# TensorE's two register loops, each with twice the work in a pass

## The chip, the cores and the metric

The program runs on one core of one Trainium2 chip. The metric is the device time of one execution in microseconds. Engines are named as in the profile: PE is TensorE's matmuls, PEld its weight loads (both come from one stream of instructions), DVE is VectorE, ACT ScalarE, POOL GpSimd, SP SyncE.

## The reference, cut to what matters

Four stages follow one another: a Sinkhorn scaling of 128 batches of 32 x 128 values, a mixture of experts beside a GRU, an attention layer over 128 batches of 32 tokens with 16 heads of width 8, and a second mixture of experts. The change touches the first and the third.

```python
# scaling: 31 rounds, K is (batch, 32, 128)
v_new = c_ / jnp.maximum(jnp.einsum('bnm,bnk->bmk', K, u), EPS)
u_new = r_ / jnp.maximum(jnp.einsum('bnm,bmk->bnk', K, v_new), EPS)
# attention
attn = jax.nn.softmax(jnp.einsum('bhnd,bhmd->bhnm', q, k) * (1.0 / np.sqrt(DK)), axis=-1)
y = jnp.einsum('bhnm,bhmd->bhnd', attn, v)
```

## The kernel before

Each engine has its own program; engines meet only at semaphores. No planner orders the two stretches concerned: the order is written out by hand.

**Scaling** (`sinkhorn`, L62). The 128 batches are two halves of 64. One round of TensorE is, for both halves, `to_columns` (L211, K times u: 16 matmuls a half), `turn` (L219, a transpose by matmul: 4 a half) and `to_rows` (L225, K transposed times v: 64 a half). Each of these float32 matmuls is two loads and two matmuls in TensorE's stream, so a round is 336 loads and 336 matmuls. VectorE clamps and inverts between them (`clamp` L283, `invert` L287, `rows` L294) and writes the next u into `u_pad` at L301, one half after the other. TensorE's rounds are a register loop of 31 passes (L235). Its waits are for a count that depends on the round: `u_ready[h]` ahead of `to_columns(h)`, `v_den[h]` ahead of `turn(h)`, `v_ready[h]` ahead of `to_rows(h, part)`. SyncE loads the weights of the next stage (L133 to L142, `x_nt` among them) once `u_mm[1]` has reached 2, so when TensorE has ended its second round.

**Attention** (`attend_and_route`, L1179). The 128 batches are 16 chunks of 8. `body(c, k, i)` (L1408) is TensorE's work beside chunk c: `scores` of c, the turned probabilities of c-1 (`turn`), `project` and `values` of c+1, the output of c-2 (`turn_output`, `project_output`) and `mix` of c-1; in even chunks also `rank`, which places tokens of earlier chunks. k is the buffer, i counts pairs of chunks. Chunks 0, 1, 14 and 15 are written out; chunks 2 to 13 are a register loop of six passes, two chunks a pass (L1433). `past(c, n)` (L1318) is true for any chunk in a register, so that the waits in the loop are all there. The other engines have these chunks written out, without a register loop.

The stream of TensorE as compiled holds 6,788 instructions without labels: the scaling loop's pass is 679 of them, the attention loop's 886 (854 loads and matmuls, 32 for TensorE's sequencer: register arithmetic, waits, the branch).

Of the kernel before, what the change touches and what calls it, by code (L numbers as in the profile page):

```python
# [16 lines left out]
MU, TOL, EPS, ITERS = 0.1, 1e-9, 1e-12, 31  # L17
# [44 lines left out]
def sinkhorn(nc, io, consts, K, KT, u_last, v_last, early, x_n):  # L62
# [6 lines left out]
    with ExitStack() as ctx:  # L69
# [51 lines left out]
        with nc.Block() as block:  # L121

            @block.sync
            def _(sp):
                sp.dma_start(r_t[:], io["r_t"]).then_inc(s["cr_in"], 16)
                sp.dma_start(c_t[:], io["cond_s"]).then_inc(s["cr_in"], 16)
                for c in range(LOADS):
                    sp.dma_start(Kv[:, c * GL:(c + 1) * GL, :], xv[:, c * GL:(c + 1) * GL, :]).then_inc(x_in[c], 16)
                for c in range(LOADS):
                    sp.dma_start(KT[:, c * W:(c + 1) * W], io["x_t"][:, c * W:(c + 1) * W]).then_inc(xt_in[c], 16)  # L130

                sp.wait_ge(u_mm[1], 2)
                sp.dma_start(early.wx[:], io["gru_wx"].rearrange("(g p) d -> p g d", p=P)).then_inc(early.gru_in, 16)  # L133
                sp.dma_start(early.wh[:], io["gru_wh"].rearrange("(g p) d -> p g d", p=P)).then_inc(early.gru_in, 16)
                sp.dma_start(early.wp[:], io["gru_wp"]).then_inc(early.gru_in, 16)
                sp.dma_start(early.bias[:], io["gru_b"]).then_inc(early.gru_in, 16)
                sp.dma_start(early.h_in[:], io["cond_t"]).then_inc(early.gru_in, 16)
                sp.dma_start(early.up[:], io["up0_t"]).then_inc(early.ffn_in, 16)
                sp.dma_start(early.down[:], io["down0_t"].rearrange("(j p) d -> p j d", p=P)).then_inc(early.ffn_in, 16)
                sp.dma_start(x_n[:], io["x_nt"]).then_inc(early.ffn_in, 16)  # L140
                sp.dma_start(early.gate_w[:], io["gate_w0_t"]).then_inc(early.gate_in, 16)
                sp.dma_start(early.gate_b[:], io["gate_b0"].broadcast_to([P, 8])).then_inc(early.gate_in, 16)  # L142
# [61 lines left out]
            @block.tensor  # L204
            def _(pe):
                mm = nc.tensor.matmul
                pe.wait_ge(s["made"], 15)
                pe.wait_ge(s["ksums"], LOADS)
                mm(ps_s[:, 0:G], same_batch[:], ksum[:], start=True, stop=True).then_inc(s["sums_mm"], 1)

                def to_columns(h):  # L211
                    for i4 in range(TI):
                        for j in range(TJ):
                            g = h * HG + j * TI + i4
                            last = mm(ps_v[h][32 * j:32 * j + 32, 0:D], u_pad[:, h, j, 32 * i4:32 * i4 + 32], K[:, g * D:(g + 1) * D],  # L215
                                      start=i4 == 0, stop=i4 == TI - 1)
                    last.then_inc(v_mm[h], 1)

                def turn(h):  # L219
                    for q in range(4):  # L220
                        last = mm(ps_t[h][32 * q:32 * q + 32, 0:HBT], den_v[:, h, 32 * q:32 * q + 32],
                                  pick[:].rearrange("p j i -> p (j i)"), start=True, stop=True)
                    last.then_inc(t_mm[h], 1)

                def to_rows(h, part):  # L225
                    for g in range(part * HG // 2, (part + 1) * HG // 2):
                        for q in range(BG):
                            b = h * HBT + g * BG + q
                            k = g * BG + q
                            last = mm(rows_u[h][32 * q:32 * q + 32, g, :], KT[:, b * N:(b + 1) * N],  # L230
                                      v_cur[:, h, k:k + 1].broadcast_to([P, WIDE]), start=True, stop=True)
                    if part == 1:
                        last.then_inc(u_mm[h], 1)

                with nc.tensor.Fori(0, ITERS) as i:  # L235
                    for h in range(HALVES):
                        pe.wait_ge(u_ready[h], i + 1)
                        to_columns(h)
                    for h in range(HALVES):
                        pe.wait_ge(v_den[h], i + 1)  # L240
                        turn(h)
                    for h in range(HALVES):
                        pe.wait_ge(v_ready[h], i * 2 + 1)
                        pe.wait_ge(s["kt_scaled"], 2 * h + 2)
                        to_rows(h, 0)
                        pe.wait_ge(v_ready[h], i * 2 + 2)
                        to_rows(h, 1)

            @block.vector
            def _(dve):  # L250
# [928 lines left out]
def attend_and_route(nc, io, consts, xn_t, rows, late, setup, tables, sorted_x):  # L1179
# [4 lines left out]
    NC = B // CB  # L1184
# [16 lines left out]
    with ExitStack() as ctx:  # L1201
# [60 lines left out]
        with nc.Block() as block:  # L1262
# [52 lines left out]
            def _(pe):  # L1315
                mm = nc.tensor.matmul

                def past(c, n):  # L1318
                    return not isinstance(c, int) or c >= n

                def project(c, k):
                    pe.wait_ge(x_in, c + 1)
                    if past(c, 1):
                        pe.wait_ge(qk_out, c)
                    mm(ps_qk[:, 0, :], w_qkv[:, 0, :], xs[:, k], start=True, stop=True)
                    mm(ps_qk[:, 1, :], w_qkv[:, 1, :], xs[:, k], start=True, stop=True).then_inc(qk_mm, 1)
# [12 lines left out]
                def scores(c):  # L1339
                    pe.wait_ge(qk_out, c + 1)  # L1340
                    if past(c, 1):
                        pe.wait_ge(sub_done, c)
                    pe.sem_inc(scoring, 1)
                    for n in range(CB * R):
                        g, q, r = n // 16, (n + n // 4) % 4, n % 4
                        b = g * BG + q
                        band = slice(32 * r, 32 * r + 32)
                        last = mm(ps_s[32 * q:32 * q + 32, r, g * P:(g + 1) * P], qs[band, b, :],
                                  km[band, b].rearrange("p j n -> p (j n)"), start=True, stop=True)
                    last.then_inc(s_mm, 1)  # L1350
# [26 lines left out]
                def turn_output(c, k):  # L1377
                    pe.wait_ge(on_done, c + 1)
                    if past(c, 1):
                        pe.wait_ge(ot_out, c)  # L1380
                    if not isinstance(c, int) or c + 3 <= NC:
                        pe.wait_ge(v_read, c + 3)
                    for g in range(GR):
                        last = nc.tensor.transpose(ps_ot[:, g * P:(g + 1) * P], on[:, k, g * P:(g + 1) * P], ident[:])
                    last.then_inc(ot_mm, 1)
# [11 lines left out]
                def rank(i):  # L1397
                    pe.wait_ge(hot_done, i)
                    pe.wait_ge(carried, i)
                    pe.wait_ge(slots_done, i)  # L1400
                    mm(ranked, ident[:], carry[:, None, :].broadcast_to([P, PAIR + 1, E]), start=True, stop=False)
                    mm(ranked[:, 0:PAIR, :], before[:], hot[:], start=False, stop=False)
                    for t in range(PAIR):
                        last = mm(ranked[:, t + 1:PAIR + 1, :], every[:], hot[:, t, None, :].broadcast_to([P, PAIR - t, E]),
                                  start=False, stop=t == PAIR - 1)
                    last.then_inc(r_mm, 1)

                def body(c, k, i):  # L1408
                    if k == 0 and past(c, 2):
                        pe.wait_ge(sub_done, c)  # L1410
                        rank(i)
                    if k == 1 and past(c, 3):
                        pe.wait_ge(slots_done, i + 1)
                    scores(c)
                    if past(c, 2):
                        turn_output(c - 2, k)
                    if past(c, 1):
                        turn(c - 1, 1 - k)
                    if not isinstance(c, int) or c + 1 < NC:
                        project(c + 1, 1 - k)  # L1420
                        values(c + 1, 1 - k)
                    if past(c, 2):
                        project_output(c - 2, k)
                    if past(c, 1):
                        mix(c - 1, 1 - k)
# [4 lines left out]
                values(0, 0)  # L1430
                body(0, 0, 0)
                body(1, 1, 0)
                with nc.tensor.Fori(1, NC // 2 - 1) as i:  # L1433
                    body(i * 2, 0, i)
                    body(i * 2 + 1, 1, i)
                body(NC - 2, 0, NC // 2 - 1)
                body(NC - 1, 1, NC // 2 - 1)
                turn(NC - 1, 1)
# [473 lines left out]
```

## Time and profile before

| what | value |
|---|---|
| median of 3 runs | 595.06 us (594.9 to 595.75) |
| the profiled execution's own time | 594.51 us |
| its span, first to last instruction | 592.8 us |
| PE busy | 497.4 us, 84% of the span |
| mean granted TensorE clock | 0.958 |
| scaling loop, 31 rounds | 15.3 to 183.9 us of the span |
| attention loop, 6 passes | 395.8 to 468.5 us of the span |

The rows below give times in microseconds from the span's start. A timeline merges equal instructions: start, length, engine, line, operation, count, and in brackets how long the engine had been idle and what ended that. "issue" there means that no semaphore explains the idle time.

### The profile page before, as it was taken

The numbers are of one execution on the slowest core, as the hardware profiler recorded it, in microseconds if no ns is written. First come the engines' busy times: TensorE is split into PE (matmuls) and PEld (weight loads), VectorE is DVE, ScalarE is ACT, GpSimd is POOL, SyncE is SP. The second block draws the span as 40 slices with busy tenths as digits, with TensorE's granted clock in tenths as the row PEclk, the third lists the DMA queues.
The fourth block names the chain that finished last, engine by engine and source line by source line (L and its number), as shares of the span: only waits on it lengthen the run. The fifth ranks groups of instructions, "written<-read, shape, count | busy, mean of one in ns | idle before, by whom it ended". The sixth has DMA issues, their size and how long they took to land. (4 is left out here: it accounts for less than half of the span.)

```text
span 592.8 us, 35596 instructions
## 1 busy us (share of the span) xinstructions
PE 497.4 (84%) x15374; PEld 409.5 (69%) x15374; DVE 361.5 (61%) x1231; ACT 282.6 (48%) x691; POOL 137.7 (23%) x250
## 2 busy tenths in 40 slices
PE   0798989889896999899999769778999960699994
PEld 0688888888885654566666559566777740699994
DVE  4755555555556666656666447556999986355552
ACT  5221222221221694355555334576887831577772
POOL 2111111111110000000000021043476775155553
PEclk9999999999998999999999988799999995699998
DMA  8060000000000017594230002000011122233430
GB/s 273 18 231 0 0 0 0 0 0 0 0 0 2 0 33 153 127 329 79 72 90 0 2 1 77 2 3 3 0 53 42 39 87 85 78 107 101 116 102 16
DMA packets 22655, 34.38 MB, mean 58 GB/s; under 512 B 3617, under 2 KB 15910, under 8 KB 22217
## 3 DMA queue, kind: packets, MB, share of 16 engines
q1 hardware_dynamic: 19824, 27.23, 16.7%
q0 software_dynamic: 2784, 6.56, 3.1%
q8 instruction: 26, 0.43, 0.3%
q14 instruction: 21, 0.16, 0.1%
HBM read 25.98 MB, written 8.26 MB: 58 GB/s over the span
## 5 line engine op out<-in xcount | busy, mean ns | idle before, releaser
L230 PE MATMUL ps_u<-v_cur,buf_b 128*32 128x32 f32 x7936 | 77.8, 197 | 2.1 <-DVE v_cur L292 1.3
L230 PEld LDWEIGHTS ps_u<-v_cur,buf_b 128*32 128x32 f32 x7936 | 74.1, 109 | 5.7 <-DVE v_cur L292 1.7
L215 PE MATMUL ps_v<-buf_a,u_pad 128*32 128x128 f32 x1984 | 61.9, 278 | 7.3 <-issue 6.1
L215 PEld LDWEIGHTS ps_v<-buf_a,u_pad 128*32 128x32 f32 x1984 | 53.5, 111 | 10.9 <-issue 9.3
L583 PE MATMUL ps_h<-buf_c,up 128*128 128x512 f32 x96 | 50.9, 627 | 0.4 <-DVE buf_c L781 0.2
L1717 POOL DMA_INDIRECT out<-yb,token_i x39 | 38.4, 986 | 49.0 <-DVE resid L1819 47.9
L195 ACT ACTIVATE over<-u_diff 128x32 f32<-128x32 f32 x31 | 7.1, 230 | 88.9 <-POOL u_diff L175 88.9
L179 POOL TENSOR_TENSOR u_hist<-inv_u,r_sum 128x16 f32 x62 | 13.7, 221 | 136.5 <-DVE inv_u L299 136.5
L1740 PE MATMUL m_h<-xT,w_near 128*128 128x128 f32 x312 | 42.9, 282 | 0.0
L1750 PE MATMUL m_y<-w,hid_t 128*128 x312 | 41.3, 275 | 0.1
L1740 PEld LDWEIGHTS m_h<-xT,w_near 128*128 128x128 f32 x312 | 39.5, 199 | 0.2 <-ACT xT L1780 0.2
L285 DVE TENSOR_SCALAR den_v<-ps_v 128x128 f32<-128x128 f32 x62 | 18.1, 291 | 35.1 <-PE ps_v L215 35.1
L1280 POOL TENSOR_TENSOR vb<-vn,row_mask 128x1024 f32<-128x1024 f32 x16 | 30.3, 1892 | 37.5 <-DVE var L1568 22.3
L956 POOL MEMSET eps<- 128x1 f32 x1 | 0.1, 98 | 166.8 <-POOLq L516 166.8
L1750 PEld LDWEIGHTS m_y<-w,hid_t 128*128 128x128 f32 x312 | 38.0, 192 | 0.3 <-issue 0.3
L1835 DVE TENSOR_TENSOR yb<-m_y,resid 128x128 f32<-128x128 f32 x39 | 11.4, 292 | 38.1 <-PE m_y L1750 38.1
L1273 POOL DMA_INDIRECT sorted_x<-rows,slot_i x32 | 31.7, 990 | 11.4 <-issue 7.6
L695 ACT ACTIVATE relu<-ps_h 128x512 f32<-128x512 f32 x48 | 28.3, 589 | 12.3 <-PE ps_h L583 12.3
L292 DVE RECIPROCAL v_cur<-ps_vt 128x32 f32<-128x32 f32 x124 | 34.0, 324 | 0.1
L202 ACT COPY v_hist<-v_cur 128x64 f32 x62 | 15.2, 244 | 37.6 <-DVE v_cur L292 37.6
L298 DVE TENSOR_TENSOR den_u<-ps_u,least 128x16 f32<-128x16 f32 x62 | 10.8, 173 | 35.1 <-PE ps_u L230 35.1
L593 PE MATMUL ps_y<-act,down 128*128 128x512 f32 x64 | 31.3, 593 | 0.0
(305 smaller groups left out, 1106.3 us busy)
## 6 DMA issues: line engine op xcount, KB each, us to landing
cw_b<-cw_d SPq DMA_DIRECT2D x16, 512.0 KB, 7.8
xt<-sorted_x SPq DMA_DIRECT2D x39, 136.0 KB, 2.2
w<-in_w SPq DMA_DIRECT2D x2, 2048.0 KB, 17.1
buf_a<-in_x SPq DMA_DIRECT2D x4, 512.0 KB, 5.8
buf_b<-in_x_t SPq DMA_DIRECT2D x4, 512.0 KB, 7.1
buf_d<-in_x_nt SPq DMA_DIRECT2D x1, 2048.0 KB, 10.2
sorted_x<-nobody SPq DMA_DIRECT2D x1, 1088.0 KB, 4.7
out<-yb,token_i POOLq DMA_INDIRECT x39, 2.4
```

The source lines that it names most:

```text
L215: last = mm(ps_v[h][32 * j:32 * j + 32, 0:D], u_pad[:, h, j, 32 * i4:32 * i4 + 32], K[:, g * D:(g + 1) * D], start=i4 == 0, stop=i4 == TI - 1)
L230: last = mm(rows_u[h][32 * q:32 * q + 32, g, :], KT[:, b * N:(b + 1) * N], v_cur[:, h, k:k + 1].broadcast_to([P, WIDE]), start=True, stop= ...
L285: v.tensor_scalar(den_v[:, h, :], ps_v[h][:, 0:D], EPS, None, ALU.max).then_inc(v_den[h], 1)
L292: v.reciprocal(v_cur[:, h, bs], ps_t[h][:, bs]).then_inc(v_ready[h], 1)
L583: mm(ps_h[p % 2][:], up[:, j * P:(j + 1) * P], pt_n[:, q * W:(q + 1) * W], start=True, stop=True).then_inc(h_mm, 1)
L593: mm(ps_y[q % 2][:], down[:, ORDER[k], :], held(p), start=k == 0, stop=k == J - 1).then_inc(y_mm, 1)
L695: fn(relu[:, n % S.RELUS, :], ps_h[p % 2][:], ACT.Relu).then_inc(relu_done, 1)
L1273: g.indirect_dma_start(sorted_x, bass.IndirectOffsetOnAxis(ap=tables.slot_i[:, t:t + 1], axis=0), rows[:, t, :], None).then_inc(tables.sen ...
L1280: g.tensor_tensor(vb[:, k % 2].rearrange("p b j r e -> p (b j) r e")[:, :, :, 0:DK], vn[:, k % 2, :].rearrange("p (a d) -> p a d", d=DK)[: ...
L1717: nc.gpsimd.indirect_dma_start(out, bass.IndirectOffsetOnAxis(ap=token_i[:, d:d + 1], axis=0), yb[:, k, :], None, bounds_check=T - 1, oob_ ...
L1740: last = mm(ps_h[d % 2][:, q * P:(q + 1) * P], w1_near[:, d % NEAR, q * P:(q + 1) * P], x_t[:, d % 2, :], start=True, stop=True)
L1750: last = mm(ps_y[d % 2][:, 0:D], hid_t[:, d % 2, q, :], w2[:, bass.ds(at + q * D, D)], start=q == 0, stop=q == Q - 1)
```

## The change

TensorE's scaling loop becomes round 0 written out and a register loop of 15 passes with two rounds each. Its attention loop becomes three passes of four chunks each in place of six of two. The same work is done in the same order with waits for the same counts; no other engine's program changes. TensorE's stream grows by two more copies of a scaling round and by two more copies of an attention chunk.

```diff
--- before.py
+++ after.py
@@ -232,7 +232,7 @@
                     if part == 1:
                         last.then_inc(u_mm[h], 1)
 
-                with nc.tensor.Fori(0, ITERS) as i:
+                def round_of(i):
                     for h in range(HALVES):
                         pe.wait_ge(u_ready[h], i + 1)
                         to_columns(h)
@@ -245,6 +245,11 @@
                         to_rows(h, 0)
                         pe.wait_ge(v_ready[h], i * 2 + 2)
                         to_rows(h, 1)
+
+                round_of(0)
+                with nc.tensor.Fori(0, ITERS // 2) as n:
+                    round_of(n * 2 + 1)
+                    round_of(n * 2 + 2)
 
             @block.vector
             def _(dve):
@@ -1430,9 +1435,11 @@
                 values(0, 0)
                 body(0, 0, 0)
                 body(1, 1, 0)
-                with nc.tensor.Fori(1, NC // 2 - 1) as i:
-                    body(i * 2, 0, i)
-                    body(i * 2 + 1, 1, i)
+                with nc.tensor.Fori(0, NC // 4 - 1) as n:
+                    body(n * 4 + 2, 0, n * 2 + 1)
+                    body(n * 4 + 3, 1, n * 2 + 1)
+                    body(n * 4 + 4, 0, n * 2 + 2)
+                    body(n * 4 + 5, 1, n * 2 + 2)
                 body(NC - 2, 0, NC // 2 - 1)
                 body(NC - 1, 1, NC // 2 - 1)
                 turn(NC - 1, 1)
```

## Rows read from the trace of the kernel before

**Rows 1.** The page, parts 1 and 3: engines; TensorE's instruction queue.
```profile
PE 497.4 (84%) x15374; PEld 409.5 (69%) x15374; DVE 361.5 (61%) x1231; ACT 282.6 (48%) x691; POOL 137.7 (23%) x250
...
q8 instruction: 26, 0.43, 0.3%
```

**Rows 2.** Groups by line: busy us, mean ns of one | idle before.
```profile
L230 PEld LDWEIGHTS ps_u<-v_cur,buf_b 128*32 128x32 f32 x7936 | 74.1, 109 | 5.7 <-DVE v_cur L292 1.7 <-issue 0.7
...
L215 PEld LDWEIGHTS ps_v<-buf_a,u_pad 128*32 128x32 f32 x1984 | 53.5, 111 | 10.9 <-issue 9.3 <-DVE u_pad L267 1.4
```

**Rows 3.** Timeline of a steady round: start, length, engine, line, [idle before].
```profile
50.28 0.23 DVE L301 TENSOR_TENSOR u_pad<-inv_u,r_blk 128x64 f32<-128x64 f32 x1
...
51.07 1.69 PEld L215 LDWEIGHTS ps_v<-buf_a,u_pad 128*32 128x32 f32 x64 [0.31 <-issue]
...
51.41 0.22 DVE L301 TENSOR_TENSOR u_pad<-inv_u,r_blk 128x64 f32<-128x64 f32 x1
...
53.09 0.29 DVE L285 TENSOR_SCALAR den_v<-ps_v 128x128 f32<-128x128 f32 x1 [0.58 <-PE ps_v L215]
...
53.44 0.16 PEld L221 LDWEIGHTS ps_vt<-pick,den_v 128*32 128x32 f32 x8 [0.46 <-DVE den_v L285]
```

**Rows 4.** Timeline, weight loads alone, of the first rounds.
```profile
19.38 1.25 PEld L230 LDWEIGHTS ps_u<-v_cur,buf_b 128*32 128x32 f32 x128 [0.30 <-DVE v_cur L292]
22.06 0.20 PEld L230 LDWEIGHTS ps_u<-v_cur,buf_b 128*32 128x32 f32 x10 [1.44 <-DVE v_cur L292]
23.01 1.10 PEld L230 LDWEIGHTS ps_u<-v_cur,buf_b 128*32 128x32 f32 x118 [0.75 <-issue]
24.45 1.69 PEld L215 LDWEIGHTS ps_v<-buf_a,u_pad 128*32 128x32 f32 x64 [0.34 <-issue]
...
35.11 1.69 PEld L215 LDWEIGHTS ps_v<-buf_a,u_pad 128*32 128x32 f32 x64 [0.31 <-issue]
```

**Rows 5.** DMA view, 19.4 to 22.3 us in 40 slices, busy tenths.
```profile
DMA  0000000000000009000000000000000000000000
```

**Rows 6.** The same, 396 to 410 us, slices of 0.35 us.
```profile
DMA  0000100000000002000000000000010000000001
...
q8 instruction: 4, 0.07, 2.0%
```

**Rows 7.** Timeline, weight loads of the attention loop's first pass.
```profile
399.60 0.70 PEld L1335 LDWEIGHTS ps_vv<-w_qkv,xs 128*32 128x32 f32 x64 [0.33 <-issue]
...
401.85 0.27 PEld L1348 LDWEIGHTS ps_ss<-km,qs 32*32 32x32 f32 x31 [0.18 <-issue]
404.17 0.25 PEld L1348 LDWEIGHTS ps_ss<-km,qs 32*32 32x32 f32 x33 [2.05 <-issue]
...
408.54 0.59 PEld L1373 LDWEIGHTS ps_o<-vb,prob_t 128*32 128x32 f32 x56 [0.23 <-issue]
409.66 0.40 PEld L1401 LDWEIGHTS ps_ss<-carry,ident 128*128 128x128 f32 x2 [0.53 <-issue]
```

**Rows 8.** Stretches: busy (x) of each engine, clock, DMA share.
```profile
395.80:409.60 13.80, 11.15 (x427) 8.98 (x427) 8.00 (x13) 10.36 (x24) 4.46 (x4) 1.00 0.02 4
...
421.10:432.70 11.60, 10.90 (x427) 9.08 (x427) 10.91 (x36) 9.35 (x23) 6.69 (x6) 1.00 0.06 22
```

**Rows 9.** DMA queues of 411 to 469 us, passes two to six.
```profile
q0 software_dynamic: 672, 1.95, 9.5%
q14 instruction: 2, 0.02, 0.1%
```

**Rows 10.** DMA queues of 250 to 258 us, under a large load.
```profile
q1 hardware_dynamic: 310, 3.08, 98.8%
q8 instruction: 1, 0.02, 0.7%
```

**Rows 11.** SyncE's issues in the scaling loop.
```profile
29.61 0.38 SPq L133 DMA_DIRECT2D gru_wx<-in_gru_wx  x1
...
32.99 0.55 SPq L140 DMA_DIRECT2D buf_d<-in_x_nt  x1
```

## The prediction

> **What bounds the kernel now.** I read the page's busy shares first: TensorE works for 84% of the span, more than any other engine [rows 1]. Then the groups by line: the loads of the scaling loop alone are 7936 + 1984 of 15374 [rows 1, 2], and ahead of L215 they stand idle for 9.3 us that no semaphore explains, some 0.3 us a round. Then one steady round: to_rows ends, TensorE's loads are idle for 0.31 us, and L215 begins at 51.07 though the first half's u was ready at 50.51 (50.28 + 0.23) [rows 3]. That is the loop's branch. A round is (35.11 - 24.45) / 2 = 5.33 us [rows 4]. In the attention loop TensorE is busy for 10.9 of 11.6 us of a steady pass and VectorE for 10.9 [rows 8]; here too loads stand idle at the branch, for 0.53 us [rows 7].
>
> What I looked for next is what the change adds: instructions. TensorE's stream comes in 16 KB packets (26 of them, 0.43 MB [rows 1]). Two stalls stand in the middle of a group, where nothing is waited for: 0.75 us after the tenth load at L230 in round 0, ahead of 23.01 [rows 4], and 2.05 us after the 31st load at L1348, ahead of 404.17 [rows 7]. Counted in the stream, 3328 instructions lie between the two places, 13 times 256. So a packet is a page of 256 instructions, and both stalls stand at the first instruction of a page. Counted back from there, the page ahead of each was entered at 19.4 (a few loads into L230's first group [rows 4]) and at 400.0 (inside L1335 [rows 7]). The DMA views put the packets between: one at 20.5 [rows 5], four in the first attention pass at about 397.5, 401.4, 406.3 and 409.8 [rows 6]. So the next page is asked for when one is entered, and can run 23.01 - 19.45 = 3.56 us later in the first case, 404.17 - 400.01 = 4.16 in the second, and 408.54 - 404.17 = 4.37 in the third (0.23 us of idle time after eight loads of L1373 [rows 7]). A steady round runs its 679 instructions in 5.33 us, a page in 2.0. New code is therefore bound by the fetch, at 3.6 to 4.4 us a page; code that has run stays: in passes two to six no packet of this queue moves, only GpSimd's and the small ones of another queue [rows 9], and the first pass takes 13.8 us where a later one takes 11.6 [rows 8].
>
> By the Trainium skill ("Runtime: NRT & Kernel Launch", section on instruction fetch mechanics) crossing a 16 KiB boundary costs little, "mostly hidden", as the sequencer issues more slowly than pages come. The two stalls above speak against that for this kernel; by it the new code would be free, which is the first rival below.
>
> **The change part by part.** The sum is made against the profiled execution, 594.51 us (span 592.8, 1.7 around it); the median is 0.55 above it.
>
> 1. *Cold rounds.* Round 0 is the same. Page 2 begins at 23.01 with 237 instructions of it left. Rounds 1 and 2, hot before, are now new code: 237 + 1355 instructions end 6.2 pages after 23.01. Pages 3 to 8 are each waited for; the waits for VectorE inside them fit under the fetch. 23.01 + 6 x 3.56 = 44.4; 0.4 for the last 50 instructions and 0.4 for the branch give 45.2 for the start of round 3, which was 35.11 [rows 4]: +10.1. With 4.37 a page it is +15.
> 2. *Fetches beside the weight loads.* SyncE issues these when round 1 has ended, 29.61 before [rows 11], now about 35. So pages 7 and 8 are fetched beside them. Under a large load (98.8% of the DMA engines taken) one packet moved 5.3 us after its page was entered, at 250.05 by count [rows 10], where 1.1 is usual [rows 4, 5]. That could cost 0 to 4; I take 2.
> 3. *Branches removed from the scaling loop.* Of 30 back edges 14 remain, 14 fall away between hot rounds (those among rounds 0 to 2 are covered by the fetch). Without one, the first half's loads could start 0.31 to 0.4 earlier, as its u is long ready. The second half's cannot: they begin at 51.07 + 1.69 / 2 = 51.92, and their u is written at 51.63 and seen 0.06 later, as 53.38 to 53.44 shows [rows 3]. So 0.2 remains, and the next wait is that on VectorE's second u: 14 x 0.2 = -2.8 (0 to -5.6). The register sums for the waits run beside the loads and cost nothing; if they did not, 41 ns each, 0.6 us in all.
> 4. *Cold attention pass.* The first pass pays 13.8 - 11.6 = 2.2 for two chunks of new code [rows 8]. Now four chunks are new: +2.2 (0 to 5, by where pages end in the chunks).
> 5. *Branches removed there.* Five back edges become two. Each has an idle 0.53 [rows 7], of which some 0.25 is the rest of the boundary (arithmetic and three waits, which stay); VectorE is as busy as TensorE. -0.4 (0 to -0.8).
> 6. *Pages of the new loop bodies.* The trace shows six pages held: the attention loop lies in pages 12 to 16, with 17 fetched ahead. The new scaling loop begins 24 instructions before the end of page 2 and ends in page 8; with 9 ahead that is eight. The attention loop starts 1350 instructions later than before, in page 18, and its 1770 instructions end 43 into page 25; with 26 ahead that is nine. How many are held no row says: from six upwards. Pages are a power of two; if the buffer is too, it is eight, or 16 and more. I take eight: the scaling loop just fits, and of the attention loop page 26 drives out page 18 a moment before each of the two back edges wants it. A refetch costs 4.16 alone [rows 7], up to 7.6 if page 26 has to come first; I take 4.7: 2 x 4.7 = +9.4 (0 to 15).
>
> Sum: 10.1 + 2 - 2.8 + 2.2 - 0.4 + 9.4 = +20.5; 594.5 + 20.5 = 615.0 in a profile, **615.6** as a median.
>
> The same section of the Trainium skill gives TensorE's instruction memory as 128 KiB, 2048 instructions, and says that a taken branch to a page outside the window waits for its fetch. By it eight pages are held, as I took.
>
> **The rivals.** (a) *New code is free* (the stalls have another cause, or pages come two ahead once a stream runs straight): only the branches count, 595.1 - 3.2 = 591.9, faster. For it: the stalls shown are few, and pages 4 to 12 show none. Against it: those pages hold long matmuls or waits of VectorE and need over 4 us anyway. This is the case on the other side; it decides if a page can run within 2.0 us of the one before. (b) *Everything stays resident* (16 pages): no term 6, 606.2. (c) *The attention loop drives out itself page by page*: the refetched page takes the place of the next one wanted, and so on, so that passes two and three are cold too: 2 x 4.4 more than the forecast, 624.4. A buffer refilled in turn does this; one whose place follows from the address does not. (d) *The scaling loop overflows too* (six or seven pages): 14 passes of 5.3 pages x 3.56 = 18.9 where 10.4 would do, some +120: 730 or more. (e) *Fetches overlap better than the single stalls show*, at about 3 us a page: around 600.
>
> **How the numbers follow.** Forecast 0.31; (b) 0.24; (c) 0.24; (a) 0.08; (e) 0.06; (d) 0.05; no measurable change, gains and losses even, 0.02. The range runs from 602 (case b with a fetch-free transfer and more from the branches) to 632 (case c with 4.37 us a page): 0.8. A measurement of this kernel can tell 0.2% from no change. Faster is (a), 0.08; within 0.2% 0.02; slower is the rest, 0.90.
>
> **What would show it.** Term 1: loads at L230 and L215 of rounds 1 and 2 with stalls of 1.5 to 2 us without a releaser, 256 instructions apart, and round 3 begun near 45. Term 2: the last two of these longer. Term 3: every second idle time ahead of L215 gone, a pair of rounds 10.4 us long. Term 4: the pass over chunks 2 to 5 near 27.5. Term 6: packets of the instruction queue at the two back edges and a stall of 4 to 5 us ahead of L1401; none there is case (b), some eight packets in each later pass case (c); packets all through the scaling loop case (d). I am wrong from the start if rounds 1 and 2 run at 5.3 us.

## The result, and the profile after

| | before | after |
|---|---|---|
| median | 595.21 us (10 runs, 594.66 to 597.84) | 618.04 us (9 runs, 613.08 to 620.06) |
| ratio | | 1.037, 95% interval 1.034 to 1.040 |
| profiled execution, own time | 594.51 us | 619.07 us |
| its span | 592.8 us | 617.3 us |

The change makes the kernel slower: by 22.8 us between the medians, and by 3.7% in the ratio, whose interval leaves out 1. The forecast was 615.6 us, range 602 to 632, slower with 0.90.

First the page of the changed kernel, parts 1, 2 and 3: busy us, the granted clock in 40 slices, and TensorE's instruction queue.

```profile
PE 507.4 (82%) x15374; PEld 416.4 (67%) x15374; DVE 361.9 (59%) x1231; ACT 283.1 (46%) x691; POOL 137.9 (22%) x250
...
PEclk9987999999999799999999989898997995599998
...
q8 instruction: 44, 0.72, 0.5%
```

Against [rows 1]: the same 15374 matmuls, but the instruction queue has moved 44 packets in place of 26. The stream has grown by 2230 instructions, 8.7 pages of 256, so some nine packets are new code and nine more were fetched a second time. The clock row has 8 in the third slice (31 to 46 us) and 7 in the fourth (46 to 62 us); before, it has 9 in each of the first twelve.

The same weight loads come in the same order in both kernels, so one can subtract the start of the same load and see where the time went:

| load that begins | before, us | after, us | difference | lost in between |
|---|---|---|---|---|
| round 1 | 24.45 | 24.46 | 0.0 | |
| round 2 | 29.78 | 34.94 | 5.2 | 5.2 |
| round 3 | 35.11 | 50.10 | 15.0 | 9.8 |
| round 5 | 45.75 | 62.22 | 16.5 | 1.5 |
| after round 30 | 185.24 | 198.60 | 13.4 | -3.1 |
| chunk 2, attention loop | 395.83 | 408.12 | 12.3 | -1.1 |
| chunk 6, second pass | 421.21 | 435.98 | 14.8 | 2.5 |
| chunk 10, third pass | 444.68 | 464.25 | 19.6 | 4.8 |
| chunk 14, after the loop | 468.40 | 492.11 | 23.7 | 4.1 |
| last load | 584.95 | 609.50 | 24.6 | 0.9 |

The rounds that were hot before and are new code now, as the timeline of weight loads has them (start, length, count, idle time before):

```profile
24.46 0.36 PEld L215 LDWEIGHTS ps_v<-buf_a,u_pad 128*32 128x32 f32 x11
26.71 1.35 PEld L215 LDWEIGHTS ps_v<-buf_a,u_pad 128*32 128x32 f32 x51 [1.89 <-issue]
...
30.37 1.30 PEld L230 LDWEIGHTS ps_u<-v_cur,buf_b 128*32 128x32 f32 x127 [0.68 <-issue]
34.04 1.04 PEld L230 LDWEIGHTS ps_u<-v_cur,buf_b 128*32 128x32 f32 x69 [2.37 <-issue]
...
37.64 0.15 PEld L215 LDWEIGHTS ps_v<-buf_a,u_pad 128*32 128x32 f32 x7 [0.26 <-issue]
...
43.77 1.80 PEld L230 LDWEIGHTS ps_u<-v_cur,buf_b 128*32 128x32 f32 x128 [4.01 <-issue]
49.51 0.45 PEld L230 LDWEIGHTS ps_u<-v_cur,buf_b 128*32 128x32 f32 x25 [3.95 <-issue]
50.10 3.19 PEld L215 LDWEIGHTS ps_v<-buf_a,u_pad 128*32 128x32 f32 x64
...
62.22 1.74 PEld L215 LDWEIGHTS ps_v<-buf_a,u_pad 128*32 128x32 f32 x64 [0.34 <-issue]
...
67.21 0.82 PEld L215 LDWEIGHTS ps_v<-buf_a,u_pad 128*32 128x32 f32 x32
68.20 0.81 PEld L215 LDWEIGHTS ps_v<-buf_a,u_pad 128*32 128x32 f32 x32 [0.17 <-DVE u_pad L306]
...
72.65 1.69 PEld L215 LDWEIGHTS ps_v<-buf_a,u_pad 128*32 128x32 f32 x64 [0.32 <-issue]
```

This answers to [rows 4], where rounds 1 and 2 had no idle time in the middle of a group. Now the loads stop 11 into L215, and then at L230 again and again with "issue" as the only reason. The stream from 23.32 to 26.71 holds 127 loads, 127 matmuls and 2 instructions of the sequencer, 256 in all. Counted on in this way, each of these stops is the first instruction of a page, to within one: page 3 at 26.71, 4 at 30.37, 5 at 34.04, 6 at 37.64, 7 at 43.77, 8 at 49.51. The distances are 3.39 (from 23.32), 3.66, 3.67, 3.60, 6.13 and 5.74 us. The last two stand beside the next stage's weight loads. Without such a transfer other runs show up to 3.99 (`scaling_alone`, from 23.18 to 27.17). From 62.22 the pairs run at (72.65 - 62.22) = 10.43 us, where two rounds took 10.66; inside a pair L215's first half follows L230 at once (67.21), and its second half waits 0.17 us for VectorE (68.20).

Then the stretches between these points (us, busy (count) of PE, PEld, DVE, ACT, POOL, clock, DMA share, GB/s):

```profile
34.90:50.10 15.20, 7.14 (x361) 6.29 (x352) 2.90 (x12) 1.13 (x5) 0.70 (x3) 0.72 0.68 228
50.10:62.20 12.10, 11.39 (x672) 10.33 (x672) 5.97 (x25) 2.27 (x10) 1.39 (x6) 0.84 0.00 0
62.20:72.60 10.40, 9.63 (x672) 8.82 (x672) 5.75 (x25) 2.27 (x10) 1.40 (x6) 1.00 0.01 2
408.10:435.90 27.80, 24.04 (x854) 19.55 (x854) 18.57 (x44) 19.27 (x45) 8.93 (x8) 0.94 0.02 4
435.90:464.20 28.30, 22.14 (x854) 18.18 (x854) 23.85 (x79) 19.35 (x45) 17.12 (x15) 0.99 0.09 31
464.20:492.10 27.90, 25.19 (x854) 20.32 (x854) 20.67 (x62) 18.46 (x44) 15.24 (x15) 0.89 0.13 44
```

In round 2's stretch PE is busy for 7.1 of 15.2 us and the granted clock averages 0.72, so part of it at 1.2 GHz; the next pass begins at that level (L215 at 50.10 takes 3.19 us for 64 loads, 1.69 at 2.4 GHz) and costs 12.1 us where 10.4 is usual. The clock is also down behind the 5.44 us stop shown below, and the third attention pass has 0.89 in the mean. The three attention passes take 27.8, 28.3 and 27.9 us; before, the same chunks took 25.4, 23.5 and 23.7.

The back edges of the attention loop in the changed kernel, weight loads:

```profile
435.98 0.30 PEld L1406 LDWEIGHTS ps_ss<-carry,ident 128*128 128x128 f32 x2 [0.51 <-issue]
...
464.25 0.50 PEld L1406 LDWEIGHTS ps_ss<-carry,ident 128*128 128x128 f32 x2 [5.44 <-issue]
```

The idle time ahead of the first is the usual 0.51 us, ahead of the second 5.44. The DMA views of the second pass, of the 5.8 us about that second branch, and of the third pass:

```profile
q0 software_dynamic: 213, 0.65, 8.2%
q14 instruction: 2, 0.02, 0.2%
```
```profile
DMA  0000996096000000000000000000000000000000
...
q8 instruction: 2, 0.03, 4.0%
```
```profile
q8 instruction: 7, 0.11, 1.8%
```

No packet of TensorE's queue (q8) in the second pass up to 458; two at once, at about 459.8, behind the branch; seven in the third pass, all for code that had run twice.

### The profile page after: what moved, and what is told of

It reads as the page before. It is cut to its first block and busy times, and to the rows that moved or that the text cites. A ratio compares the mean times of both kernels' runs of the same rounds, so it can differ in the third digit from the quotient of the medians.

```text
span 617.3 us, 35540 instructions
## 1 busy us (share of the span) xinstructions
PE 507.4 (82%) x15374; PEld 416.4 (67%) x15374; DVE 361.9 (59%) x1231; ACT 283.1 (46%) x691; POOL 137.9 (22%) x250
## 5 line engine op out<-in xcount | busy, mean ns | idle before, releaser
L230 PE MATMUL ps_u<-v_cur,buf_b 128*32 128x32 f32 x7936 | 79.5, 199 | 12.4 <-issue 11.0
L230 PEld LDWEIGHTS ps_u<-v_cur,buf_b 128*32 128x32 f32 x7936 | 75.3, 110 | 16.4 <-issue 11.6
L215 PE MATMUL ps_v<-buf_a,u_pad 128*32 128x128 f32 x1984 | 67.3, 287 | 5.8 <-issue 4.4
L215 PEld LDWEIGHTS ps_v<-buf_a,u_pad 128*32 128x32 f32 x1984 | 55.6, 115 | 10.7 <-issue 6.4
L1285 POOL TENSOR_TENSOR vb<-vn,row_mask 128x1024 f32<-128x1024 f32 x16 | 30.3, 1891 | 45.6 <-DVE var L1575 23.7
```

Source lines behind the costliest of these rows:

```text
L1285: g.tensor_tensor(vb[:, k % 2].rearrange("p b j r e -> p (b j) r e")[:, :, :, 0:DK], vn[:, k % 2, :].rearrange("p (a d) -> p a d", d=DK)[: ...
```

## The experiments

Differences are between the medians of the kernel and of the one before on the same chip, beside the ratio of the two kernels and its 95% interval; that ratio is not formed from the medians, so the two can differ by 0.15%. The edits of the two turned loops at the end are shown against the kernel before, all others against the changed kernel. Stage figures are from the profiles, by the start of the same load as in the table above, and against the profile of [rows 1].

**The scaling half alone** (`scaling_alone`): the attention loop as before.

```diff
-                with nc.tensor.Fori(0, NC // 4 - 1) as n:
-                    body(n * 4 + 2, 0, n * 2 + 1)
...
+                with nc.tensor.Fori(1, NC // 2 - 1) as i:
+                    body(i * 2, 0, i)
+                    body(i * 2 + 1, 1, i)
```

> The change in the scaling loop alone; the attention loop is that of before. Theory (new code comes at 3.4 to 3.7 us a page of 256 instructions, over 5 us beside the weight loads): rounds 1 and 2 end some 15 us later than before, round 3 runs partly at half clock (+1.4), and 13 to 14 pairs of rounds save 0.24 each (-3.2): +13 to the kernel before, about 608, with 5 packets more in the instruction queue than before (31). Rival (a doubled body costs something in every pass, in its register sums or its branch): the loss is spread over all passes and rounds 1 and 2 take 5.3 us each.

Measured: 607.23 us against 594.36 (+12.9), ratio 1.0231 (1.0200 to 1.0262), 31 packets. Rounds 1 and 2 lose 15.4 us (the load of round 3 is 15.7 late, that of round 1 was 0.3 late), rounds 3 and 4 another 1.2, and the pairs up to round 30 give back 3.1. The theory's numbers hold, and the loss stands in the first pass and the one behind it; the rival would have spread it.

**The attention half alone** (`attention_alone`): the scaling loop as before.

```diff
-                round_of(0)
-                with nc.tensor.Fori(0, ITERS // 2) as n:
-                    round_of(n * 2 + 1)
-                    round_of(n * 2 + 2)
+                with nc.tensor.Fori(0, ITERS) as i:
+                    round_of(i)
```

> The change in the attention loop alone; the scaling loop is that of before. By count the loop begins in the last instructions of page 12 and ends in page 19; with page 20 fetched ahead that is nine pages. Theory (eight pages are held): page 20 is asked for when page 19 is entered, 225 instructions before the branch, so page 12 is gone at one or both back edges: a branch of about 5 us each time, and a cold pass behind it (4 to 5 us): +10 to +18, 605 to 613, and 10 to 18 packets more than the loop needs once. Rival (sixteen pages or more are held): +2, 597, and no packet in passes two and three.

Measured: 617.55 us against 594.36, ratio 1.0399 (1.0368 to 1.0430), 48 packets: +23.2, more than the +10 to +18 expected. Alone this half costs more than together with the other, because the code lies elsewhere: the loop's nine pages are 12 to 20, page 19 is entered 225 instructions before the branch and not 43, and the loop's first five instructions are the end of page 12. Weight loads at the first back edge:

```profile
420.40 0.66 PEld L1376 LDWEIGHTS ps_o<-vb,prob_t 128*32 128x32 f32 x64
425.13 0.29 PEld L1404 LDWEIGHTS ps_ss<-carry,ident 128*128 128x128 f32 x1 [4.07 <-issue]
428.02 0.29 PEld L1404 LDWEIGHTS ps_ss<-carry,ident 128*128 128x128 f32 x1 [2.60 <-issue]
...
428.50 1.07 PEld L1351 LDWEIGHTS ps_ss<-km,qs 32*32 32x32 f32 x64
```

Two stops, 4.07 us for page 12 and 2.60 for page 13 right behind it. The second pass then moves packets all the way (DMA view, 434 to 459 us):

```profile
q8 instruction: 7, 0.11, 1.8%
```

The stretches of its three passes, and of the same chunks before:

```profile
394.30:425.10 30.80, 23.56 (x854) 19.10 (x854) 20.10 (x52) 20.05 (x46) 10.59 (x9) 0.93 0.02 4
425.10:459.30 34.20, 25.35 (x854) 20.48 (x854) 22.94 (x70) 18.84 (x44) 15.02 (x15) 0.85 0.09 29
459.30:489.80 30.50, 25.11 (x854) 20.34 (x854) 21.07 (x62) 18.39 (x44) 15.75 (x16) 0.85 0.12 41
```
```profile
395.80:421.20 25.40, 22.05 (x854) 18.07 (x854) 18.60 (x44) 19.37 (x46) 8.93 (x8) 1.00 0.01 3
421.20:444.60 23.40, 22.30 (x854) 18.39 (x854) 22.00 (x71) 18.53 (x45) 15.24 (x14) 1.00 0.09 33
444.60:468.40 23.80, 22.35 (x854) 18.62 (x854) 22.38 (x71) 18.47 (x45) 17.08 (x16) 1.00 0.13 45
```

Passes two and three, 34.2 and 30.5 us where 23.4 and 23.8 would do, are cold, and the clock in them is 0.85 in the mean. So more pages are needed than are held, and the refetched page does drive out the next one.

**Three rounds written out** (`three_out`): attention as before; no doubled body in the scaling.

```diff
-                round_of(0)
-                with nc.tensor.Fori(0, ITERS // 2) as n:
-                    round_of(n * 2 + 1)
-                    round_of(n * 2 + 2)
+                for i in range(3):
+                    round_of(i)
+                with nc.tensor.Fori(3, ITERS) as i:
+                    round_of(i)
```

> The kernel before with rounds 0, 1 and 2 of the scaling written out and a loop of 28 passes with one round each: as much new code as in the change and one copy more (round 3), but no branch saved except the first three and no doubled body. Theory: rounds 1 and 2 cost +15 as in the changed kernel and round 3, new too, another 4 to 5; three branches save 0.7: +19 to +21, about 615. Rival (the doubled body is at fault, not new code): 595.

Measured: 613.42 us against 594.36 (+19.1), ratio 1.0336 (1.0303 to 1.0368). Round 3 begins at 50.26 (15.2 late), round 4 at 59.48 (19.1 late), and from there to round 30 the difference is 19.0 to 19.1 throughout. New code alone costs it; no doubled body is needed.

**Weight loads later** (`late_loads`): the changed kernel, SyncE's loads moved behind round 7.

```diff
-                sp.wait_ge(u_mm[1], 2)
+                sp.wait_ge(u_mm[1], 8)
```

> The changed kernel with one number changed: SyncE issues the next stage's weight loads after TensorE's eighth round instead of its second. Theory (the pages at 37 and 43 us waited behind these loads, 6.1 and 5.7 us where 3.6 is usual): the pages cost 3.6 us all, -4.6 to the changed kernel, and up to 1 more as less of the time is at half clock: 612 to 614. Rival (pages late in the loop are slow for another reason): 618 as the changed kernel.

Measured: 616.54 us against 594.36 (+22.2), ratio 1.0364 (1.0326 to 1.0402): above the 612 to 614 expected. The stops in question, weight loads:

```profile
34.90 0.97 PEld L230 LDWEIGHTS ps_u<-v_cur,buf_b 128*32 128x32 f32 x68 [2.65 <-issue]
...
35.79 2.96 PEld L215 LDWEIGHTS ps_v<-buf_a,u_pad 128*32 128x32 f32 x63
...
43.00 1.20 PEld L230 LDWEIGHTS ps_u<-v_cur,buf_b 128*32 128x32 f32 x128 [2.29 <-issue]
46.55 0.45 PEld L230 LDWEIGHTS ps_u<-v_cur,buf_b 128*32 128x32 f32 x25 [2.35 <-issue]
47.14 3.19 PEld L215 LDWEIGHTS ps_v<-buf_a,u_pad 128*32 128x32 f32 x64
```

Page 8 begins 3.55 us after page 7, and page 7 (43.00) 8.10 after page 5 (34.90). In the changed kernel these are 5.74 and 43.77 - 34.04 = 9.73. So the three distances are 3.8 us shorter without the weight loads beside them; the pages ahead of them took 0.9 longer here (34.90 against 34.04), and round 3 begins at 47.14, 3.0 earlier. The contention is there, but smaller than the 4.6 I had put on it: page 6 begins at 38.51 here, so page 7 still comes 4.49 us behind it, with the L215 loads ahead of it at half clock (2.96 us for 63). Round 3 still takes 3.19 us for its first 64 loads. Of the 3.0 us gained at round 3, 2.7 are left behind round 30, 1.5 at chunk 2 and 1.5 at the last load. In the medians it is not told from the spread of these kernels: 1.0364 against 1.037.

**Padding, first form** (`pad`): the changed kernel with its code moved by 196 instructions, PAD = 49 matmuls of float32 whose result nobody reads.

```diff
+                for _ in range(PAD):
+                    mm(ps_s[:, 64:96], ident[:], ones[:, 0:32], start=True, stop=True)
                 pe.wait_ge(s["ksums"], LOADS)
```

> The changed kernel with 49 idle matmuls (196 instructions) ahead of TensorE's first wait for the row sums, where TensorE has nothing to do; they write a part of a bank that nobody reads. They only shift the code behind them: the attention loop now begins 5 instructions into page 19 and ends in page 25, seven pages and one fetched ahead, eight in all, where the changed kernel has nine. Theory (eight pages are held): no packet of the instruction queue in passes two and three, the second branch takes 0.2 us and not 5.1, and the third pass is not cold: -8 to -9 to the changed kernel, about 609. Rival (a buffer of seven or less, or refetches that have nothing to do with the count of pages): 618. The scaling loop's rounds 1 and 2 stay as they are, within 1 us.

Measured: 617.17 us against 594.54, ratio 1.0379 (1.0344 to 1.0414), 36 packets. As a total it shows nothing, since the padding itself is in the way:

```profile
4.96 20.98 PEld L210 LDWEIGHTS ps_sum<-ones,ident 128*128 128x128 f32 x98 [4.96 <-POOL ident L166]
```

98 loads of 128 rows took 21 us, and round 0 began 12.5 us late. By stages the theory holds: from the start of the second pass to chunk 14 nothing is lost (24.4 and 24.3 late). It was repeated with smaller matmuls.

**Padding, second form** (`pad_short`), with the changed kernel again on the same chip (`after_again`).

```diff
+                for n in range(PAD):
+                    q = 32 * (n % 4)
+                    mm(ps_s[q:q + 32, 64:72], ident[:, 0:32], ones[:, 0:8], start=True, stop=True)
                 pe.wait_ge(s["ksums"], LOADS)
```

> The padding again with 49 idle matmuls of 32 rows in place of 128, in four quadrants in turn, so that they end before the row sums are there (the first padding ran into them and began round 0 some 12 us late). Same 196 instructions, same places of the loops. Theory: round 0 begins within 1 us of before, rounds 1 and 2 cost 14 to 15 as in the changed kernel, the attention loop's passes two and three show no packet: 8 to 9 less than the changed kernel on the same chip, about 608. Rival: no gain.

> The changed kernel once more, on the chip of the next two, as their measure: 1.037 times the kernel before, 616 to 618. All theories agree.

Measured: the changed kernel 619.84 us, ratio 1.0419 (1.0363 to 1.0475); with the padding 607.21 us, ratio 1.0209 (1.0174 to 1.0245), 36 packets. That is 12.6 less on the same chip, 8 to 9 expected. In the profiles the two differ by 12.1 at the last load: 9.2 of it are passes two and three (from chunk 6 to chunk 14 `after_again` loses 9.0, this kernel gains 0.2), 0.6 the first pass, 1.7 what lies ahead of it, though the padding delays round 0 by 2.0 (rounds 1 and 2 then lose 12.7 and not 15.2; their page ends lie elsewhere), and 0.5 what lies behind. The stretches of its three passes:

```profile
407.30:433.30 26.00, 22.92 (x854) 18.41 (x854) 18.67 (x44) 19.51 (x45) 8.93 (x8) 1.00 0.02 4
433.30:456.60 23.30, 22.10 (x854) 18.21 (x854) 21.90 (x71) 18.06 (x45) 15.24 (x14) 1.00 0.09 34
456.60:480.30 23.70, 22.42 (x854) 18.52 (x854) 22.28 (x71) 18.37 (x45) 17.09 (x16) 1.00 0.12 44
```

23.3 and 23.7 us, as before the change, and TensorE's queue does not appear in the DMA view of them (434 to 480 us):

```profile
q0 software_dynamic: 624, 1.81, 11.0%
q14 instruction: 2, 0.02, 0.1%
```

Same instructions, same loop; it only begins 5 instructions into a page and so takes seven pages with one ahead, and not eight with one ahead.

**The last round written out instead of the first** (`last_out`): attention as before.

```diff
-                round_of(0)
                 with nc.tensor.Fori(0, ITERS // 2) as n:
-                    round_of(n * 2 + 1)
-                    round_of(n * 2 + 2)
+                    round_of(n * 2)
+                    round_of(n * 2 + 1)
+                round_of(ITERS - 1)
```

> Scaling loop of 15 passes with rounds 2n and 2n + 1, and round 30 written out behind it; attention loop of before. As much code as in the scaling half of the change, but round 30 and not round 2 is the third copy. Theory: round 1 costs 5 as before, round 30 costs 3 to 4 (its two new pages come with no other transfer about, and the page after the loop is already there), 14 to 15 branches save 0.24 each: -3.5; the half clock of round 3 mostly falls away: +5 to the kernel before, about 600. Rival (what costs is not the order in which new code is met): +13 as in the change's scaling half alone.

Measured: 598.11 us, ratio 1.0057 (1.0036 to 1.0079): +3.6, where +5 was expected. Round 1 costs 5.3, round 30 3.1 (two stops, 0.47 and 2.35 us), the pairs between them give back 3.8, and behind round 30 another 2.3 comes back. The same amount of new code costs 9.3 less than in `scaling_alone`: only one new round lies in the first pass, ahead of the weight loads, and round 2 runs at full clock (36.1 to 41.1 us, mean 1.00; round 1 had 0.71).

**A version without new rounds: the loop turned** (`rotated`), a first form:

```diff
+                first_part(0)
+                with nc.tensor.Fori(0, ITERS - 1) as i:
+                    second_part(i)
+                    first_part(i + 1)
+                second_part(ITERS - 1)
```

`first_part` is to_columns of both halves and turn(0), `second_part` the rest of a round.

> The kernel before with its one-round scaling loop turned: to_columns and turn(0) of round 0 stand ahead of the loop, a pass is turn(1) and to_rows of a round and to_columns and turn(0) of the next, and the last round's rest stands behind it. The branch then lies ahead of the wait for VectorE's second den_v, where TensorE's loads stand idle for 0.46 us anyway. Theory: the idle time ahead of L215 goes in all 30 rounds (0.24 each, as the second half of u allows, -7.2); one more copy of a round is new code, in two places, +1.9 in the first pass and +1.5 to 2 behind the loop: -3.4, about 591.5. Rival (the branch costs as much where it stands now): 597 to 598, the new code alone.

Measured: 593.31 us against 594.54, ratio 0.9984 (0.9963 to 1.0005): not told from no change, and short of the 3.4 us expected. By stages the rounds gain 0.246 each (round 5 to round 30: 6.16 us), as expected; the first pass loses 1.7 and the rest of round 30, new code, 2.7. These stages are of an execution of 590.54 us, the fastest of its twelve, so the median cannot be read off them.

**The loop turned, second form** (`turned_whole`):

```diff
+                columns(0)
+                with nc.tensor.Fori(0, ITERS) as i:
+                    rest(i)
+                    columns(i + 1)
```

`columns` is the wait for u and to_columns of both halves, `rest` the rest of a round.

> The one-round scaling loop turned at another place: to_columns of round 0 stands ahead of the loop, a pass is the rest of a round and to_columns of the next, 31 passes; the last pass does a to_columns more than is needed, whose result nobody reads. The branch lies ahead of turn(0), and the wait for the second den_v behind it has 0.46 us to spare. New code is 128 instructions only. Theory: -7.2 for the branches, +1.9 for the first pass (page 3 is met in it), +0.4 for the last to_columns: -4.9, about 590, a ratio of 0.992. Rival (the branch is not hidden there, as turn(0) itself comes later and VectorE's reciprocals with it): +1 to +2.

Measured: 591.41 us against 594.87, ratio 0.9935 (0.9913 to 0.9958): faster than the kernel before by 3.5 us, 0.6%, where 4.9 were expected. Its weight loads in a steady round:

```profile
50.84 2.38 PEld L230 LDWEIGHTS ps_u<-v_cur,buf_b 128*32 128x32 f32 x256
53.16 0.82 PEld L215 LDWEIGHTS ps_v<-buf_a,u_pad 128*32 128x32 f32 x32
54.14 0.81 PEld L215 LDWEIGHTS ps_v<-buf_a,u_pad 128*32 128x32 f32 x32 [0.17 <-DVE u_pad L308]
54.94 0.24 PEld L221 LDWEIGHTS ps_vt<-pick,den_v 128*32 128x32 f32 x8
55.64 0.16 PEld L221 LDWEIGHTS ps_vt<-pick,den_v 128*32 128x32 f32 x8 [0.47 <-DVE den_v L292]
...
58.22 0.82 PEld L215 LDWEIGHTS ps_v<-buf_a,u_pad 128*32 128x32 f32 x32
```

No idle time with "issue" is left; the branch now lies ahead of the L221 group at 54.94, and the wait for den_v behind it is as long as in [rows 3]. A round takes 58.22 - 53.16 = 5.06 us where it took 5.33. The profile also shows the price: the new code in rounds 0 and 1 makes the loads of round 2 begin 3.0 us late (32.82 against 29.78), where 1.9 had been put. Its profiled execution was the slowest of its eight (593.22 of 590.41 to 593.22), so the median is not read off its stages.

## Why the prediction was right, and where it was not

The main mechanism was right: new code at the pace of the fetch, and an attention loop one page too large for what is held. The terms gave +20.5; the profiled executions differ by 24.6 and the medians by 22.8, so that the median comes closer to the forecast than the stages do. Three steps missed: the clock was left out, the contention was put too low, and term 6 has its size by another path than the one written down, which is luck.

- *The bound on new code* (a page asked for when the one before is entered, usable 3.56 us later) held within about 0.4 us: 3.39, 3.66, 3.67 and 3.60 us in the four pages that met no other transfer, and up to 3.99 in the other runs. `three_out` shows that it needs nothing but new code.
- *Term 1*, +10.1, is about sound, a little small: six undisturbed pages are 3.39 + 5 x 3.65 = 21.6 us, which from 23.32 puts page 8 at 45.0 and round 3, with the same 0.8 behind it, at 45.8, 10.6 late. `late_loads` measures 12.0, with pages 3.66, 3.94, 3.94, 3.61, 4.49 and 3.55 us apart.
- *Term 2* was mis-sized: 2 put for contention, with 4 as the upper end. The two distances exceed 3.65 by 4.6; `late_loads` takes 3.8 of that away, and the rest stays open.
- *A term was missing*: from 43.6 to 53.9 us, so from the end of the 4.01 us stop on, the clock is at its lower level, and rounds 3 and 4 cost 1.5 us more, where the missing branch should have saved 0.2. I had not priced it, and not the same behind the 5.44 us stop of the attention loop either.
- *Term 3*, -2.8 with 0.2 a branch: -3.1 over 13 pairs, 0.24 each. The limit is the one named: L215's second half waits 0.17 us for VectorE's u.
- *Term 4*, +2.2: 2.5 in the first pass. It depends on where pages end: 0.7 to 2.5 in the kernels here with both halves, 5.4 in `attention_alone`. *Term 5*, -0.4: the difference falls by 0.5 between chunks 6 and 8, inside a pass.
- *Term 6* came to the right size by another way, and that is luck. +9.4 was to be two refetches of one page, one at each back edge. Measured is +8.9: none at the first back edge (0.51 us), 5.44 at the second, and a cold third pass, 4.1. So the step "page 26 drives out page 18 a moment before each of the two back edges" failed at the first, and "only that page" at the second; behind the second the mechanism of rival (c) ran, page after page, for one pass in place of two. `attention_alone` shows (c) in full, with 10.7 and 6.8 us lost in its last two passes. At the first back edge nothing was driven out: the second pass fetched nothing. Why is only argued: page 25 had itself only just come (its packet moved at 433.0 us; in `after_again` its first load waits for 0.45), and the branch came 0.2 us behind its first load, before the next request was out. The scaling loop shows the same: page 8, waited for until 49.51, is followed by the branch 0.2 us later; no packet moves from 49.5 to 62.3, and the one for page 9 comes at 62.5, behind the next branch, when page 8 had not been waited for. In `attention_alone`, where 225 instructions lie in between, the request was out and the first back edge cost 4.07 and 2.60.
- *Eight pages held*: shown from both sides. Nine are too many (the changed kernel, `attention_alone`), eight fit (`pad_short`, and the scaling loop of the changed kernel, pages 2 to 8 and page 9 ahead, where no packet moves from 62.6 us to its end). By the Trainium skill ("Runtime: NRT & Kernel Launch", section on instruction fetch mechanics) TensorE's instruction memory holds 128 KiB, eight blocks of 16 KiB; these runs agree. The window that the prediction takes from the same section of the Trainium skill is, in its words, the "current 2-page window"; here branches of the attention loop went back over 886 instructions, more than three pages, with no packet [rows 9], and that measurement decides. The same section of the Trainium skill calls the cost of crossing a block mostly hidden; here it was not, at 5.33 us for 679 instructions, 7.8 ns each, and the measured 3.4 to 4.0 us a page decide.
- *Beside the terms*: the code between the two loops lost 1.1 us less and the part behind them 0.9 more; I had given page ends outside the loops no term.
- *The rivals*: (a) fell with rounds 1 and 2 at 10.5 and 15.2 us, where hot ones take 5.3; (b) with the nine refetched packets; (d) with the hot pairs of 10.4 us; (e) with 3.4 us and more a page.

## What to carry to other kernels

Before a loop on an engine is unrolled, count its instructions: what has not run yet comes at the pace of the fetch (here 3.4 to 4.0 us for 256 TensorE instructions, against 2.0 us hot), and a loop body with the page ahead of it has to fit what is held, or later passes are cold; a few instructions more or less ahead of the loop can decide. The gain of an unrolled branch is only what the next dependency leaves of it, here 0.24 of 0.31 to 0.4 us. Where a branch is in the way, move it to a place where the engine waits anyway: that brought what unrolling was to bring, with some 130 instructions of new code in place of 1350.

## What the runs showed that I had not expected

- The two halves of the change cost 12.9 and 23.2 us alone and 22.8 together: the place of the second loop's code, moved by the first, is worth more than 10 us.
- The stops cost clock as well: it is 0.72 on average in 34.9 to 50.1 us, and the first L215 group behind takes 3.19 us in place of 1.69. In `late_loads` (3.19) and `three_out` (3.22) it is the same. How long a stop has to be is not shown: in `last_out` the mean is 0.71 from 25.4 to 36.1 us, with no stop over 1.8.
- A loop that began a few instructions before a page's end paid twice when it had been driven out: 4.07 and 2.60 us in `attention_alone`.
